# Shared feed-forward in blocks of 512 tokens, weights stationary, products left untransposed

### What is the reference?

```python
def geglu(x, w1, w2, w3):
    return jax.nn.gelu(x @ w1, approximate=False) * (x @ w2) @ w3    # 256 -> 1024 -> 256
xf = x.reshape(-1, C)
shared = geglu(xf, w1s, w2s, w3s)
idx = jnp.argmax(xf @ Wg, axis=-1)
final = jnp.zeros_like(xf)
for e in range(8):
    final = final + jnp.where((idx == e)[:, None], geglu(xf, W1[e], W2[e], W3[e]), 0.0)
return (shared + final).reshape(B, T, C)
```

### What does the change do?

Shared tokens are taken in 8 blocks of 512, each in 8 chunks of 128 hidden columns. The up projection has the weights stationary and x moving (128x512), so that products come out with hidden columns on partitions, which the down projection takes as stationary operand. A block's down projection adds up over the eight chunks in two banks, two tiles in each, which a matmul of zeros clears first. x is split into its parts once per block. These parts lie in memory of weight slot 1, so the first expert's weights are loaded later: most behind the first chunk of the last block, the last part behind the last up projection. Routed tiles stay as they were.

```diff
@@ -139,15 +139,14 @@
            KC + 11: [(1, CTX_T[0])], KC + 12: [(1, CTX_T[1])], KC + 13: [(1, PROJECT[0])], KC + 14: [(1, PROJECT[1])]}
 
 
-NEXT_A = {(0, 0): CTX_T[0], (0, 2): CTX_T[1], (1, 0): PROJECT[0], (1, 2): PROJECT[1],
-          (2, 0): "normalise", (2, 1): X1_T[0], (2, 2): X1_T[1], (3, 0): ROUTER}
-A_PLACES = {}
-for a_block in range(EARLY_A, NBLK):
-    for (tile_j, tile_at), a_k in NEXT_A.items():
-        A_PLACES[(a_block - EARLY_A) * JB + tile_j, tile_at] = (a_block, a_k)
-A_PLACES.update({(0, 0): (1, "normalise"), (0, 1): (1, X1_T[0]), (0, 2): (1, X1_T[1]), (1, 0): (1, ROUTER),
-                 (1, 1): (2, CTX_T[0]), (1, 2): (2, CTX_T[1]), (2, 0): (2, PROJECT[0]), (2, 1): (2, PROJECT[1]),
-                 (2, 2): (2, "normalise"), (3, 0): (2, X1_T[0]), (3, 1): (2, X1_T[1]), (3, 2): (2, ROUTER)})
+CHUNKS = BLK // P * 2
+assert CHUNKS * P == INTER
+NEXT_A = (CTX_T[0], CTX_T[1], PROJECT[0], PROJECT[1], "normalise", X1_T[0], X1_T[1], ROUTER)
+A_PLACES = {((a_block - EARLY_A) * CHUNKS + n, 0): (a_block, a_k) for a_block in range(EARLY_A + 1, NBLK) for n, a_k in enumerate(NEXT_A)}
+A_PLACES.update({(0, 0): (1, "normalise"), (1, 0): (1, X1_T[0]), (1, 1): (1, X1_T[1]), (2, 0): (1, ROUTER),
+                 (2, 1): (2, CTX_T[0]), (3, 0): (2, CTX_T[1]), (3, 1): (2, PROJECT[0]), (4, 0): (2, PROJECT[1]),
+                 (5, 0): (2, "normalise"), (6, 0): (2, X1_T[0]), (6, 1): (2, X1_T[1]), (7, 0): (2, ROUTER)})
+NEXT_X = 4
 LAST_A = max(A_PLACES)
 
 
@@ -273,6 +272,13 @@
         s_late.close()
         s_attn.close()
         s_bias.close()
+        s_block = ExitStack()
+        sb = pool_of(s_block)
+        sb("first_ups", [P, 2 * WCOLS])
+        xb_parts = [[sb(f"xb0_{part}", [P, CB, BLK], FP32R) for part in ("hi", "lo")]]
+        sb("second_ups", [P, 2 * WCOLS])
+        xb_parts.append([sb(f"xb1_{part}", [P, CB, BLK], FP32R) for part in ("hi", "lo")])
+        s_block.close()
         sb = pool_of(s_ffn)
         slot_place.append(sb("slot_place1", [P, 2 * 3 * WCOLS]))
 
...
@@ -419,6 +426,8 @@
         a_bank = psum[:, 7, :]
         r_ranks, r_totals = psum[:, 7, 0:TILES * EXPERTS], psum[:, 7, TILES * EXPERTS:2 * TILES * EXPERTS]
         f_h = lambda half, m: psum[:, 2 * half + m, :]
+        b_h = lambda n, m: psum[:, 2 * (n % 2) + m, :]
+        b_y = lambda pair: psum[:, 4 + pair, :].rearrange("p (j c) -> p j c", c=EMBD)
         f_ht, f_y, f_xt = psum[:, 4:6, :], psum[:, 6, 0:EMBD], psum[:, 7, 0:CB * P]
 
         LATE = ("turn_sums", "context")
...
@@ -622,6 +631,18 @@
                     sp.dma_start(w_parts[:, slot, part, :, :].rearrange("p m n -> p (m n)").rearrange("p (c n) -> p c n", n=BLK).bitcast(FP32),
                                  parts_d[e, part].rearrange("c p n -> p c n")).then_inc(parts_loaded, 16)
 
+            half_of = lambda slot, part, c0, c1: w_parts[:, slot, part, :, :].rearrange("p m n -> p (m n)").rearrange("p (c n) -> p c n", n=BLK)[:, c0:c1, :].bitcast(FP32)
+            w3_at, all_at = 2 * WCOLS // BLK, 3 * WCOLS // BLK
+
+            def load_first_expert():
+                sp.wait_ge(f1_done, (NBLK - 1) * CHUNKS + 1)
+                sp.dma_start(half_of(1, 0, 0, all_at), parts_d[0, 0].rearrange("c p n -> p c n")).then_inc(parts_loaded, 16)
+                sp.dma_start(half_of(1, 1, 0, w3_at), parts_d[0, 1, 0:w3_at].rearrange("c p n -> p c n")).then_inc(parts_loaded, 16)
+
+            def load_last_half():
+                sp.wait_ge(f1_done, NBLK * CHUNKS + 1)
+                sp.dma_start(half_of(1, 1, w3_at, all_at), parts_d[0, 1, w3_at:all_at].rearrange("c p n -> p c n")).then_inc(last_half_loaded, 16)
+
             def parts_there(e):
                 sp.wait_ge(parts_loaded, 32 * (e + 1))
                 sp.sem_inc(w_split, 1)
@@ -634,11 +655,6 @@
                     sp.wait_ge(av_done, HEADS * BATCH * KC + CREDIT_AV)
                 for g in range(QB):
                     sp.dma_start(x_res_of(a)[g * VCOLS:(g + 1) * VCOLS, :, :], by_group(x_in, a, g)).then_inc(x_res_loaded, 16)
-                if a == EARLY_A:
-                    load_parts(0)
-                if a == EARLY_A + 1:
-                    sp.wait_ge(w_split, 1)
-                    parts_there(0)
 
             def store_context(a):
                 sp.wait_ge(y_evac, a * JB + JB + 1)
@@ -649,11 +665,16 @@
                 sp.wait_ge(f_xt_psum, t + 1)
                 sp.dma_start(x_stage[:, :], sorted_x_d[t * P:(t + 1) * P, 0:EMBD]).then_inc(stage_loaded, 16)
 
-            for a in range(NBLK - 1):
+            for a in range(NBLK - 2):
                 store_context(a)
+            load_first_expert()
+            store_context(NBLK - 2)
             sp.wait_ge(zero_filled, 16)
             sp.wait_ge(scattered, TILES * 16)
             load_stage(0)
+            sp.wait_ge(w_split, 1)
+            parts_there(0)
+            load_last_half()
             load_stage(1)
             store_context(NBLK - 1)
             sp.dma_start(ids[:, 1:1 + ROUTED_TILES].bitcast(FP32), sorted_x_d[0:ROUTED_TILES * P, EMBD:EMBD + 1].rearrange("(t p) c -> p (t c)", p=P),
@@ -952,12 +973,10 @@
                     nc.scalar.activation(dst, a_bank, ACT.Copy).then_inc(a_out, 1)
 
 
-            def high_x1(n):
-                a, j = divmod(n, JB)
-                if j == 0:
-                    act.wait_ge(a_out, a * A_STEPS + X1_T[1] + 1)
-                act.wait_ge(f1_done, 2 * n + 1)
-                nc.scalar.activation(xt_hi[:, :, :], x1_t[a % 2][:, :, j * P:(j + 1) * P], ACT.Copy).then_inc(f_xt_hi, 1)
+            def high_x1(a):
+                act.wait_ge(a_out, a * A_STEPS + X1_T[1] + 1)
+                act.wait_ge(f1_done, max(a - 1, 0) * CHUNKS + 1)
+                nc.scalar.activation(xb_parts[a % 2][0][:, :, :], x1_t[a % 2][:, :, :], ACT.Copy).then_inc(f_xt_hi, JB)
 
             def high_x(t):
                 act.wait_ge(f_xt_psum, t + 2)
@@ -979,21 +998,31 @@
                 end()
 
 
+            def chunk(n):
+                act.wait_ge(f1_done, n + 2)
+                if n >= 2:
+                    act.wait_ge(ht_lo_done, n - 1)
+                nc.scalar.activation(hidden[:, n % 2, :], b_h(n, 0), ACT.Gelu).then_inc(gelu_done, 1)
+                if (n, 0) in A_PLACES:
+                    a_evac(*A_PLACES[n, 0])
+                if n % CHUNKS == NEXT_X and n < (NBLK - 1) * CHUNKS:
+                    high_x1(n // CHUNKS + 1)
+                act.wait_ge(hidden_done, n + 3)
+                if n >= 2:
+                    before, last = divmod(n - 2, CHUNKS)
+                    if last == CHUNKS - 1:
+                        act.wait_ge(f2_done, before * JB + JB)
+                    else:
+                        act.wait_ge(down_done, before * (CHUNKS - 1) + last + 1)
+                nc.scalar.activation(ht_hi[:, n % 2 * JB:n % 2 * JB + JB, :].rearrange("p i k -> p (i k)"), hidden[:, n % 2, :], ACT.Copy).then_inc(ht_hi_done, 1)
+                if (n, 1) in A_PLACES:
+                    a_evac(*A_PLACES[n, 1])
+
             high_x1(0)
-            for n in range(TILES):
-                def beside(at):
-                    if (n, at) in A_PLACES:
-                        a_evac(*A_PLACES[n, at])
-
-                def middle():
-                    beside(0)
-                    if n + 1 < TILES:
-                        high_x1(n + 1)
-                    else:
-                        high_x(0)
-                    beside(1)
-
-                tile(n, middle, lambda: beside(2))
+            for n in range(NBLK * CHUNKS):
+                chunk(n)
+            high_x(0)
+            act.wait_ge(ht_lo_done, 2 * TILES)
             act.wait_ge(route_ready, 1)
             last = last_tile(act)
             with act.Fori(0, SURE_TILES) as t:
...
@@ -1225,20 +1254,21 @@
                     copy(logits[:, bass.ds(a * JB, JB), :], a_bank[:, 0:JB * EXPERTS].rearrange("p (j e) -> p j e", e=EXPERTS)).then_inc(a_out, 1)
 
 
-            def low_x1(n):
-                a, j = divmod(n, JB)
-                dve.wait_ge(f_xt_hi, n + 1)
-                tt(xt_lo[:, :, :], x1_t[a % 2][:, :, j * P:(j + 1) * P], xt_hi[:, :, :], ALU.subtract).then_inc(f_xt_lo, 1)
+            def low_x1(a):
+                dve.wait_ge(f_xt_hi, a * JB + JB)
+                tt(xb_parts[a % 2][1][:, :, :], x1_t[a % 2][:, :, :], xb_parts[a % 2][0][:, :, :], ALU.subtract).then_inc(f_xt_lo, JB)
 
             def low_x(n):
                 dve.wait_ge(f_xt_hi, n + 1)
                 tt(xt_lo[:, :, :].rearrange("p c k -> p (c k)"), f_xt, xt_hi[:, :, :].rearrange("p c k -> p (c k)"),
                    ALU.subtract).then_inc(f_xt_lo, 1)
 
-            def take_shared(n):
-                dve.wait_ge(f2_done, n + 1)
-                dve.wait_ge(x1_ready, n // JB + 1)
-                tt(context[:, n, :], x1[:, x1_of(n), 0:EMBD], f_y, ALU.add).then_inc(y_evac, 1)
+            def take_shared(a):
+                dve.wait_ge(f2_done, a * JB + JB)
+                dve.wait_ge(x1_ready, a + 1)
```

(90 more changed lines are left out.)

### Where does the old version spend its time?

How to read it: one execution, slowest core, us unless ns; L and a number is a source line. 1 busy time by engine, 2 the same in 40 slices (tenths; PEclk the granted TensorE clock), 3 DMA queues, 4 the chain that set the end, 5 groups by cost and what they waited for, 6 DMA issues and landing times.

```text
span 1793.2 us, 33913 instructions
## 1 busy us (share of the span) xinstructions
PE 1725.0 (96%) x10895; PEld 961.7 (54%) x10896; DVE 656.5 (37%) x1508; ACT 1161.9 (65%) x1436; POOL 534.7 (30%) x597
## 2 busy tenths in 40 slices
PE   7969999999999999999999999999999999999995
PEld 6822222222222222222222248888888888888885
DVE  6832222222222222222222244444445344444442
ACT  3359999999999999999999952222222222222221
POOL 5335353343434352525200011000004223232332
PEclk9989999999999999999999999999999999999998
DMA  7998957656565758575623213000202386626310
GB/s 195 337 204 169 257 171 144 175 139 187 128 192 123 195 124 197 123 198 121 173 51 53 47 55 123 13 12 13 59 13 69 87 318 222 220 77 215 141 37 27
DMA packets 176772, 242.19 MB, mean 135 GB/s; under 512 B 84140, under 2 KB 113326, under 8 KB 172720
## 3 DMA queue, kind: packets, MB, share of 16 engines
q1 hardware_dynamic: 142992, 142.48, 30.7%
q0 software_dynamic: 26224, 93.72, 18.0%
q10 hardware_dynamic: 7504, 5.29, 1.2%
HBM read 150.50 MB, written 91.98 MB: 135 GB/s over the span
## 4 chain that ended last, share of the span: by engine, by line
PE 92%; ACT 2%; DVE 2%; issue 1%; SPq 1%; DMA 1%; ACTq 0%; POOL 0%; POOLq 0%; DVEq 0%
PE psum L1513 27%; PE psum L1497 23%; PE psum L1588 22%; PE psum L1599 10%; PE psum L1608 3%; ACT probs L943 2%; PE psum L1547 2%; PE psum L1422 2%; PE psum L1542 1%; PE psum L1552 1%; PE psum L1435 1%; PE psum L1576 0%; SPq L520 0%; DMA k_d<-k_lo 0%; SPq L516 0%
## 5 line engine op out<-in xcount | busy, mean ns | idle before, releaser
L943 ACT ACTIVATE probs<-psum 128x1024 f32<-128x1024 f32 x1024 | 941.9, 1132 | 29.2 <-DVE psum L1165 26.2
L1513 PE MATMUL psum<-probs,v_stack 128*32 128x512 f32 x4096 | 546.4, 605 | 0.0
L1497 PEld LDWEIGHTS psum<-q_stack,k_stack 64*128 64x128 f32 x2048 | 188.8, 184 | 550.7 <-ACT probs L943 543.0
L1497 PE MATMUL psum<-q_stack,k_stack 64*128 64x512 f32 x2048 | 457.5, 493 | 17.5 <-ACT probs L943 14.8
L1165 DVE TENSOR_TENSOR psum<-psum,band 128x256 f32<-128x256 f32 (+3 forms) x608 | 217.5, 359 | 682.5 <-PE psum L1497 669.9
L1588 PE MATMUL psum<-w_parts,xt_hi 128*128 (+1 forms) x1088 | 347.1, 400 | 7.1 <-DVE xt_lo L1231 2.4
L973 ACT ACTIVATE hidden<-psum 128x512 f32<-128x512 f32 x136 | 81.4, 599 | 325.6 <-PE psum L1588 325.6
L1588 PEld LDWEIGHTS psum<-w_parts,xt_hi 128*128 128x128 f32 x1088 | 202.0, 189 | 56.8 <-issue 15.9
L789 POOL TENSOR_TENSOR pre_hi<-pre_raw,one_col 128x512 fp32r<-128x512 f32 x96 | 99.8, 1040 | 400.5 <-DMA pre_raw<-in_L_ffn_W 394.9
L1588 PE MATMUL psum<-w_parts,xt_lo 128*128 (+1 forms) x544 | 214.3, 394 | 0.0
L1599 PE MATMUL psum<-w_parts,ht_hi 128*128 (+1 forms) x1088 | 201.4, 285 | 2.3 <-DVE s_rows L1248 2.3
(11 more groups left out here) (193 smaller groups left out, 1109.4 us busy)
## 6 DMA issues: line engine op xcount, KB each, us to landing
w_parts<-parts_d SPq DMA_DIRECT2D x16, 3072.0 KB, 16.7
pre_raw<-in_L_ffn_W POOLq DMA_DIRECT2D x24, 1024.0 KB, 17.6
parts_d<-pre_hi POOLq DMA_DIRECT2D x24, 1024.0 KB, 6.0
parts_d<-pre_lo POOLq DMA_DIRECT2D x24, 1024.0 KB, 9.9
k_stack<-k_d SPq DMA_DIRECT2D x64, 256.0 KB
q_stack<-q_d SPq DMA_DIRECT2D x64, 128.0 KB
k_stack<-k_d SPq DMA_DIRECT2D x64, 128.0 KB
k_stack<-far_d SPq DMA_DIRECT2D x64, 112.0 KB
```

What stands on the lines that cost most here:

```text
L943: nc.scalar.activation(probs[:, at:at + 2, :], score_buf[BUF[n]], ACT.Exp).then_inc(exp_done, 1)
L1497: last = mm(buf[:, slot, :], k_stack[par][group, kc * P:(kc + 1) * P], q_stack[par][group, at:at + BLK], start=True, stop=True)
L1513: last = mm(p_acc[b][VCOLS * qb:VCOLS * (qb + 1), :], v_stack[b][:, kc, :], probs[:, c % RING * QB + 2 * half + slot, :], start=kc == 0, s ...
```

### How fast was the old version?

| | |
|---|---|
| time, median of 3 (lowest, highest) | 1798.86 us (1796.16, 1803.28) |
| profiled execution: its time, its span | 1795.07 us, 1793.2 us |
| busy: PE, PEld, DVE, ACT, POOL | 1725.0, 961.7, 656.5, 1161.9, 534.7 us |
| mean granted TensorE clock | 0.989 |
| PE busy in 1200 to 1300 us (shared tiles), clock there | 100.00 of 100 us, 1.00 |
| PE busy in 1500 to 1600 us (routed tiles), clock there | 99.05 of 100 us, 1.00 |
| L1608, the transposes of the products: matmuls, busy | 544, 70.7 us |

### Faster or slower?

The kernel now needs 1.3% less time.

The changed kernel takes 1775.0 us (median of 4, 1772.14 to 1777.59) against 1797.51 us (median of 4, 1795.89 to 1803.28): 22.5 us less, a ratio of 0.9868, 95% interval 0.9852 to 0.9885. The forecast gave "faster by over 0.5%" a chance of 0.44, no more than "within 0.5%"; 1791 us was 16 us too much, and the range ended at 1780.

What follows compares the result with a forecast made beforehand. TensorE was taken to bound the shared stage: 19.5 us saved, less 3.5 for zeroing and 11 for stalls, routing, first split and handover, about 5 us gained, up to 8. Forecast 1791 us, range 1780 to 1802.

Steps and rivals of the forecast that it cites:

- the upper end, 8: Whole kernel: about 5 us gained in sum, up to 8 us if some of the counted costs hide.
- The main cause of the gain: Shared stage, bound by TensorE: removing the product's transposes, 0.79 us per tile, saves 2.4 us a block, 19.5 in all.
- the block's work: Shared stage, TensorE's matmuls per block: 37.2 us for four tiles become 34.8 us, of which 34.1 are the projections.
- 0.09 us at each of eight additional changes between up and down projection: Shared stage: sixteen switches between projections per block instead of eight, adding perhaps 0.09 us each.
- The zeroing matmuls: Shared stage: matmuls of 512 columns that clear banks give back 16 times some 0.22 us, 3.5 us.
- The stalls in the stage: Chunk where VectorE also normalises and subtracts: product some 0.6 us late, 3 us in five blocks; routing steps perhaps 3 more.
- the routing steps: Routing steps within the shared stage: cost perhaps 3 us more.
- The handover: Passage to the routed tiles: x split behind the last chunk, transposes wait until two banks are emptied; costs 3.5 us.
- The late load of the first expert's weights: Loaded beside the scatter: with VectorE's extra work, could hold TensorE 20 us more, giving 1812 us; slower had chance 0.12.
- the first split of x: First split of x, larger than before: costs 1.4 us.

### Why was the prediction wrong?

It forecast 1791 us (1780 to 1802): its sum came to 5 us gained, and it took the upper end, 8. The changed kernel takes 1775.0 us, 22.5 us less than before (1797.5).

**The main cause of the gain was named, but undersized, and too much was counted against it.** TensorE is the limit of the shared stage, where the 32 tiles of 128 tokens became 8 blocks of eight chunks, and the 256 transposes of the product are no longer in its queue. With 252 transposes put back into the changed kernel, where nothing waits for them, it took 1799.95 us: 25.0 us for 252 transposes, 0.10 us each, the whole gain and a little more.

**The step that failed: the block's work.** The prediction took 34.8 us for the matmuls of a block, from 37.2 before, by adding 0.09 us at each of eight additional changes between up and down projection. Measured in the last block: eight chunks of 2.73 + 1.41 us, 33.1 us, against four tiles of 9.2 us, 36.8 us. A quiet tile of the kernel before, on TensorE's timeline (L1588 up, L1599 down, L1608 transposes):

```profile
1389.09 0.70 PE L1588 MATMUL psum<-w_parts,xt_hi 128*128 128x512 f32 x2
...
1394.66 0.40 PE L1599 MATMUL psum<-w_parts,ht_hi 128*128 128x256 f32 x2
...
1397.49 1.04 PE L1608 MATMUL psum<-ident,hidden 128*128 128x128 f32 x8
1398.29 0.70 PE L1588 MATMUL psum<-w_parts,xt_hi 128*128 128x512 f32 x2
```

That is 3.7 us a block instead of 2.4, 10 us in all. Some 6 us are the changes, which cost nothing: with its transposes left out, a tile with two changes takes 8.34 us, and two chunks with four changes take 8.28. The rest, about 4 us, is that an up projection behind transposes is 0.11 us longer than one behind a down projection (5.57 against twice 2.73 us); so a tile's transposes cost 0.9 us and not 0.79. The prediction names no row for its 0.09 us. Its 2.92 us for a down projection were read where a step of the attention's output stands in front, and are 0.09 us longer than the 2.83 of the quiet tile.

**The zeroing matmuls came out right, in part by luck.** 3.5 us were forecast, 0.22 us for each of 16. In the trace a pair takes 0.24 us, about half of that, but makes the down projection behind it 0.2 us longer: 0.44 us in each of eight blocks, 3.5 us.

**The stalls in the stage were overrated.** 3 us in five blocks were forecast for the chunk in which VectorE normalises and splits x, and 3 us for the routing steps. VectorE's, TensorE's and GpSimd's timelines of that chunk in the changed kernel:

```profile
1225.83 1.38 DVE L1236 TENSOR_SCALAR x<-x,mean_var,rstd 128x256 f32<-128x256 f32 x4
1227.13 1.21 DVE L1259 TENSOR_TENSOR xb_lo<-x_t,xb_hi 128x1024 fp32r<-128x1024 f32 x1
1228.27 0.68 DVE L1399 TENSOR_TENSOR ht_lo<-hidden,ht_hi 128x512 fp32r<-128x512 f32 x1
```

```profile
1228.55 0.60 PE L1577 MATMUL psum<-ident,x 128*128 128x128 f32 x4
1229.00 0.51 PE L1683 MATMUL psum<-w_parts,ht_hi 128*128 128x256 f32 x2
```

```profile
1227.29 3.94 POOL L819 TENSOR_TENSOR x_res_late<-x_res_late,bo_row 128x1024 f32<-128x1024 f32 x1 [2.55 <-DVE x L1236]
```

The low part is ready at 1228.95 and TensorE begins at 1229.00. The sum had left out the transposes of x (0.35 us) that stand between this chunk's two projections, and counted VectorE's operations one behind the other, though their records overlap by some 0.1 us. The loss is 0.1 us per block, 0.5 in five. But nothing is left over: with the subtraction of 1.2 us done twice, one directly behind the other, the kernel took 1783.46 us, 8.5 us more. The block with the routing steps took 34.96 us, against 33.1 for eight chunks, 0.4 for zeroing and 0.67 for counting the rows: 0.8 us of waits.

**Waits of the kernel before that fell away stood in no term of the sum.** TensorE had waited 2.71 us for a normalisation in its first four tiles, which now lies behind a second chunk, and 1.80 us in front of the row counts of the routing:

```profile
1079.99 0.65 PE L1542 MATMUL psum<-ident,x 128*128 128x128 f32 x4 [2.71 <-DVE x L1207]
...
1341.61 0.70 PE L1569 MATMUL psum<-hot,below 128*128 128x256 f32 x2 [1.80 <-DVE hot L1287]
```

Neither wait is in the changed kernel: 4.5 us. In the first four tiles the granted clock had also fallen twice (0.50 in 1072 to 1074 and in 1082 to 1084 us); in the first block of the changed kernel it falls once (0.50 in 1076 to 1078 us).

**Removing the transposes alone would not have done it.** In the kernel before without the shared tiles' transposes the time was 1783.78 us, 14.0 us less and not the 28 us that 32 tiles at 0.88 us come to. TensorE then waited in places that the transposes had covered, 7.9 us in its trace, and some 3 us of the rest lie behind the shared stage. With the two steps that transpose x no longer next to each other in four blocks it was 1781.01 us. The changed kernel, in which another chunk's up projection is always at hand, is 6 to 9 us faster than these two; that this comes from the covered waits is read from the traces and was not run by itself.

**The handover was underrated.** For the passage to the routed tiles 3.5 us were forecast. TensorE waits 1.66 us until x of the first routed tile is split (VectorE is done 0.2 us before it goes on), 1.43 us until two banks are emptied, and 1.84 us in front of the next up projection, against 0.45 us before, 4.5 us more. Then that up projection takes 7.24 us instead of 5.6, as the granted clock is 0.63 from 1405 to 1409 us. Together 6.1 us. What the 1.84 us wait for, the profile does not name. The waits alone do not decide on the clock: with the subtraction done twice and a gap between, the same three waits (1.66, 1.43, 1.83 us) stand there, the clock stays at 1.00 and the up projection takes 5.70 us. The late load of the first expert's weights, which the prediction feared, holds nothing up: its last part was issued at 1389.85 us and landed 5.3 us later, before TensorE came to the transposes that wait for it (1402.03).

**Added up,** an estimate from the figures above: 29.4 us for the blocks' work (8 times 3.68), less 3.5 for zeroing, less 1.3 for stalls (0.5 and 0.8), plus 4.5 for the waits that fell away, less 0.8 for the first split of x (1.4 forecast), less 6.1 for the handover: 22.2 us, beside 22.5 measured.

**What stays open.** In the profiled execution most routed tiles, whose code is the same, are 0.1 us longer (9.89 against 9.79 us, about 2.7 us in all), which the sum above leaves out. In the six other kernels' profiles the middle tile took 9.89 us twice, 9.85 twice, 9.82 and 9.80. No run tells why.

### What carries over to other kernels?

Where TensorE has no gaps, an instruction that leaves its queue is worth the distance between two unmixed repetitions with and without it; read that from a quiet stretch and not from the records beside a change of work. A product wanted with its other axis on partitions can be had by exchanging stationary and moving operand: here the matmuls took no longer (8.28 against 8.34 us), though the new order brought zeroing matmuls (3.5 us) and a longer handover (6.1 us). An operation in a full queue can also cover waits: before counting its removal in full, look for what is issued beside it and waits for another engine.

### What did the runs show of the hardware?

**VectorE with both inputs in SBUF and GpSimd's addition exclude each other, and the one that comes first holds the other up.** GpSimd's addition of the residual (128x1024, both inputs in SBUF) takes 2.4 us when nothing is in its way (2.38 to 2.51 us before). In the changed kernel it shows 3.94 us, as it begins behind two operations of VectorE that have both inputs in SBUF and follow without a gap. With those a microsecond longer it showed 5.08 us and VectorE none the longer (1.22 us); with a gap of 0.1 us in front of the second, VectorE's operation showed 3.20 us instead of 1.22, and the kernel took 17.6 us more for it (1801.02 against 1783.46 us). In the first block GpSimd is first in the changed kernel too. VectorE's and GpSimd's timelines there:

```profile
1083.68 2.66 DVE L1399 TENSOR_TENSOR ht_lo<-hidden,ht_hi 128x512 fp32r<-128x512 f32 x1 [0.70 <-ACT ht_hi L1017]
```

```profile
1083.38 2.41 POOL L819 TENSOR_TENSOR x_res_late<-x_res_late,bo_row 128x1024 f32<-128x1024 f32 x1
```

The subtraction of 0.69 us takes 2.66 and ends 0.55 us behind the addition. The change brought this about: before, this subtraction read the transposed product from PSUM and had one input in SBUF, and its longest record was 0.69 us; in the first four tiles two such subtractions stand beside the addition, which took 2.38 us. The Trainium skill, page "SBUF — State Buffer", section "Who interferes with whom", states that a VectorE instruction with two SBUF inputs contends with a GpSimd instruction that reads SBUF, that one with at most one SBUF input, outside the two-port modes, does not, and that issue order decides who blocks. The records here agree on all three.

**A transpose of 128x128 in fp32 occupies TensorE for 0.10 us, though its record says 0.27.** Eight follow each other within 0.79 us, and a group of them makes the up projection behind it 0.11 us longer. The Trainium skill, page "TensorE: Matmul & The Clock Gate", section "Part 4: PE-mode transpose", gives about 275 ns for a bf16 transpose in one kernel's context; the records here (mean 272 ns, fp32) lie beside it, but in a full queue the distance counts, and that is less than half of it.

**A wait can cost more than itself, and its length alone does not tell when.** After a wait of 3.17 us TensorE's granted clock was 0.50 for 2 us and 0.82 for 4 us; after waits of 1.0 us in the same place the down projection took 1.52 us as ever. But in the kernel before without its transposes the clock fell to 0.50 some 3 us behind a wait of 0.69 us, and at the handover it fell in the changed kernel and stayed at 1.00 in another run with the same waits.
